# ACT's roots, rows and parts reordered at the end of the first gather, with the first row groups split inside the gather's last two turns

### What is the reference?

```python
h = jnp.maximum(_layernorm(x, axis=-1), 0.0)
x = x + _L0_gnn_ref(edge_index, h, edge_type_8, L0_gnn_weight, L0_gnn_h_bias, L0_gnn_loop_weight)
h = jnp.maximum(_layernorm(x, axis=-1), 0.0)
x = x + _L1_gnn_ref(h, src, dst, ...)
# the first step of _L1: msum = segment_sum(h[src], dst, num_segments=n)
```

### What was edited?

On ACT, the roots of all five groups used to stand ahead of the first group's rows. Now the root of group k + 1 stands ahead of the rows and part 1 of group k, and part 2 of group k - 1 follows. On DVE, the split of all five groups used to stand behind the gather. Now the rest of group 0 is made before turn 24; part 3 of group 0 and the rest of group 1 are made before turn 25; the other steps of the split follow the gather, interleaved with the scales and the last new `x`. The wait for the folded weights moves ahead of turn 24.

```diff
@@ ACT @@
             S = L["tm"]
-            for k in range(TI):
+
+            def root(k):
                 act.wait_ge(ln_var, 2 + k)
                 act.activation(std[:, some_of(k)], std[:, some_of(k)], ACT.Sqrt).then_inc(ln_std, 1)
...
                 for T_ in range(T)[some_of(k)]:
                     act.activation(H[:, T_, 0:D], x[:, T_, :], ACT.Relu, bias=nmr[:, T_:T_ + 1],
                                    scale=rstd[:, T_:T_ + 1]).then_inc(S["kept"], 1)
-
-            def split(ready):
-
-                def second(i):
-                    act.wait_ge(ds["rest"], i + 1)
-                    act.activation(part(1, 1, some_of(i)), rest(i), ACT.Copy).then_inc(ds["part2"], 1)
-                for i in range(TI):
-                    ready(i)
-                    some = some_of(i)
-                    act.activation(part(1, 0, some), H[:, some, 0:D], ACT.Copy).then_inc(ds["part1"], 1)
-                    if i:
-                        second(i - 1)
-                second(TI - 1)
-
-            def rows_h_kept(i):
-                rows_h(i)
-                act.wait_ge(L["tm"]["kept"], (i + 1) * UN)
-            split(rows_h_kept)
+                act.wait_ge(S["kept"], (k + 1) * UN)
+                act.activation(part(1, 0, some_of(k)), H[:, some_of(k), 0:D], ACT.Copy).then_inc(ds["part1"], 1)
+
+            def second(k):
+                act.wait_ge(ds["rest"], k + 1)
+                act.activation(part(1, 1, some_of(k)), rest(k), ACT.Copy).then_inc(ds["part2"], 1)
+            root(0)
+            for k in range(TI - 2):
+                root(k + 1)
+                rows_h(k)
+                if k:
+                    second(k - 1)
+            rows_h(TI - 2)
+            root(TI - 1)
+            second(TI - 3)
+            rows_h(TI - 1)
+            second(TI - 2)
+            second(TI - 1)
@@ DVE @@
-            def split(between):
-
-                def third(i):
-                    ve.wait_ge(ds["part2"], i + 1)
-                    ve.tensor_tensor(part(1, 2, some_of(i)), rest(i), part(1, 1, some_of(i)), ALU.subtract).then_inc(ds["part3"], 1)
-                for i in range(TI):
-                    some = some_of(i)
-                    ve.wait_ge(ds["part1"], i + 1)
-                    if i > 1:
-                        ve.wait_ge(ds["part3"], i - 1)
-                    ve.tensor_tensor(rest(i), H[:, some, 0:D], part(1, 0, some), ALU.subtract).then_inc(ds["rest"], 1)
-                    between(i)
-                    if i:
-                        third(i - 1)
-                third(TI - 1)
+            def first_rest1(k):
+
+                ve.wait_ge(ds["part1"], k + 1)
+                w(ve, ds["part3"], k - 1)
+                ve.tensor_tensor(rest(k), H[:, some_of(k), 0:D], part(1, 0, some_of(k)), ALU.subtract).then_inc(ds["rest"], 1)
+
+            def third1(k):
+
+                ve.wait_ge(ds["part2"], k + 1)
+                ve.tensor_tensor(part(1, 2, some_of(k)), rest(k), part(1, 1, some_of(k)), ALU.subtract).then_inc(ds["part3"], 1)
...
                     ve.wait_ge(acc_done, first_round(0) + 16 * i)
                     new_x(i - FIRST_X)
+                    if i == FIRST_X + 2:
+                        ve.wait_ge(fo["out"], FOLDED)
+                    if i > FIRST_X + 2:
+                        third1(i - FIRST_X - 3)
+                    if i >= FIRST_X + 2:
+                        first_rest1(i - FIRST_X - 2)
             rounds(0, D, "sum", beside_sum, turns=RI)
+            third1(TI - 4)
             new_scales(TI - 2)
             new_x(TI - 1)
+            first_rest1(TI - 3)
+            third1(TI - 3)
+            new_scales(TI - 1)
+            for k in (TI - 2, TI - 1):
+                first_rest1(k)
+                third1(k)
...
-            ve.wait_ge(fo["out"], FOLDED)
-            split(lambda k: new_scales(TI - 1) if k == 0 else None)
             for a, row in enumerate((biasB, biasC)):
```

### Where does the old version spend its time?

How to read it: one execution, slowest core, us unless ns; L and a number is a source line. 1 busy time by engine, 2 the same in 40 slices (tenths; PEclk the granted TensorE clock), 3 DMA queues, 4 the chain that set the end, 5 groups by cost and what they waited for, 6 DMA issues and landing times.

```text
span 2826.9 us, 32362 instructions
## 1 busy us (share of the span) xinstructions
PE 2006.9 (71%) x10926; PEld 1294.1 (46%) x10926; DVE 1620.8 (57%) x2929; ACT 540.1 (19%) x1100; POOL 1518.3 (54%) x1487
## 2 busy tenths in 40 slices
PE   3988555555770999872799999988999516446465
PEld 2544233344320878531344444434888305334354
DVE  7791376664344778315777777756021655656654
ACT  1333223332211633220000000012001211001100
POOL 0005787777776333127777777730001677777763
PEclk9999855556885999996899999999999657777787
DMA  3223646666445789336777777743333334444452
GB/s 116 113 89 120 219 130 173 165 163 168 143 131 133 277 291 334 126 127 197 223 231 223 223 224 224 223 114 115 102 101 109 93 102 132 144 150 125 147 132 86
DMA packets 245586, 454.97 MB, mean 161 GB/s; under 512 B 118028, under 2 KB 148244, under 8 KB 238641
## 3 DMA queue, kind: packets, MB, share of 16 engines
q0 software_dynamic: 88016, 283.11, 33.7%
q1 hardware_dynamic: 63646, 111.60, 11.5%
q10 hardware_dynamic: 93764, 58.28, 6.8%
HBM read 358.46 MB, written 94.48 MB: 160 GB/s over the span
## 4 chain that ended last, share of the span: by engine, by line
PE 31%; POOL 9%; DVE 5%; DMA 5%; issue 4%; DVEq 1%; ACT 0%; SPq 0%; ACTq 0%
PE ps_o L1369 14%; POOL G L786 9%; PE ps_o L1417 5%; DMA G<-table,idx 4%; PE ps_T L1349 3%; PE ps_T L1352 3%; PE ps_T L1417 2%; DVE acc L1750 2%; DVE H L2164 1%; DVE acc L1756 1%; DVE acc L1786 1%; PE ps_m L1453 1%; PE ps_T L1494 1%; PE ps_o L1475 1%; DMA G<-table_hp,idx 1%
## 5 line engine op out<-in xcount | busy, mean ns | idle before, releaser
L786 POOL DMA_INDIRECT G<-table,idx x832 | 850.0, 1022 | 258.6 <-issue 216.3
L1756 DVE TENSOR_TENSOR acc<-acc,G 128x256 f32 (+1 forms) x832 | 465.6, 560 | 313.4 <-DMA G<-table,idx 182.7
L786 POOL DMA_INDIRECT G<-table_hp,idx x416 | 440.6, 1059 | 166.4 <-issue 81.9
L1369 PE MATMUL ps_o<-x,wreg 128*128 128x512 bf16 x1875 | 410.7, 381 | 4.0 <-DVE x L2023 4.0
L1750 DVE SCALAR_TENSOR_TENSOR acc<-G,wt,acc 128x256 f32 x416 | 201.5, 484 | 216.6 <-DMA G<-table,idx 150.1
L1369 PEld LDWEIGHTS ps_o<-x,wreg 128*128 128x128 bf16 x1875 | 184.0, 98 | 234.6 <-issue 15.2
L1417 PE MATMUL ps_o<-acc,G 128*128 128x256 bf16 x1700 | 265.6, 274 | 0.0
L718 POOL DMA_INDIRECT table<-H,node_of x25 | 24.0, 961 | 319.0 <-ACT H L1116 318.7
L1196 PE MATMUL ps_o<-wreg,tile_T 128*128 128x512 f32 x400 | 180.9, 606 | 0.0
L1245 PE MATMUL ps_o<-wreg 128*128 128x100 bf16 x588 | 117.8, 370 | 87.8 <-DVE wreg L1867 87.8
L1417 PEld LDWEIGHTS ps_o<-acc,G 128*128 128x128 bf16 x1700 | 167.4, 98 | 20.3
(11 more groups left out here) (295 smaller groups left out, 3001.6 us busy)
## 6 DMA issues: line engine op xcount, KB each, us to landing
table<-G ACTq DMA_DIRECT2D x25, 1024.0 KB, 3.9
wreg<-adj_ranked SPq DMA_DIRECT2D x63, 384.0 KB, 4.5
G<-table,idx POOLq DMA_INDIRECT x832, 2.9
adj<-wreg ACTq DMA_DIRECT2D x13, 800.0 KB, 5.4
adj_ranked<-G SPq DMA_DIRECT2D x25, 416.0 KB, 7.8
G<-adj_ranked SPq DMA_DIRECT2D x25, 416.0 KB, 3.1
wreg<-adj_ranked SPq DMA_DIRECT2D x25, 416.0 KB, 5.4
adj<-acc ACTq DMA_DIRECT2D x12, 800.0 KB, 5.9
```

What stands on the lines that cost most here:

```text
L786: po.indirect_dma_start(out=gathered(width, h, u), out_offset=None, in_=table, in_offset=bass.IndirectOffsetOnAxis(ap=idx[:, kind, r:r + 1 ...
L1369: mm = pe.matmul(sum_bank(j, t)[:, :], piece_of(m, n, z - a)[:, b, (t - a) * P:(t - a + 1) * P], set_part(SETS[j][n - 1 - b], k), start=b ...
L1756: return ve.tensor_tensor(view[:, t, :], view[:, t, :], row, ALU.max if kind == "max" else ALU.add)
```

### How fast was the old version?

| what | us |
|---|---|
| median of 3 runs | 2830.98 (2829.22 to 2836.01) |
| the profiled execution's own time | 2828.99 |
| its span | 2826.9 |
| PE busy | 2006.9 (71%) |
| DVE busy | 1620.8 (57%) |
| POOL busy | 1518.3 (54%) |
| ACT busy | 540.1 (19%) |

### What was predicted before the run?

It took the DMA-bound gather, then PE idle 80.5 us until part 3 of group 0, as bounds. The split chain's 9.6 us carried through: 2831.0 - 9.6 = 2821.4 us, 8 times in 10 between 2815 and 2829.

### Faster or slower?

The kernel needs nearly the same time, 0.34% less.

| what | before | after |
|---|---|---|
| median, us | 2830.98 | 2821.31 |
| lowest and highest of 7 runs, us | 2827.53 to 2836.01 | 2819.32 to 2824.29 |
| the profiled execution's own time, us | 2828.99 | 2819.32 |
| its span, us | 2826.9 | 2817.3 |

The ratio after to before is 0.9966, with a 95% interval of 0.9955 to 0.9978. The time fell by 9.7 us, 0.34%.

A forecast was written before the change was run, and what follows sets the result against it.

The forecast's parts named there:

- PE's first wait passes from part 3 of group 0 to the first block: Dense product's start: with part 3 of group 0 made before turn 25, PE first waits for the first adjacency block.
- PE starts about 10 us earlier: Dense product's start on PE: near 909 instead of 919.2, where part 3 of group 0 ended before.
- the 3 to 4 us that the prediction had estimated: First adjacency block: estimated transfer time after POOL's issue, before PE can start.
- 1.135 for both: POOL's first block issue: possible only after the last addition; one issue takes 1.135 us.
- An early start alone would not last: Dense product: only four blocks have buffers; POOL's later issues wait for ACT's counts, 32.1 us.
- The chain of the split ends 21.5 us after the last addition: Split behind the gather: passes, scales, new x and waits take about 21.5 us, ending near 925.7, 9.6 us earlier.
- the 6 us that it gave to DVE's waits for ACT: Split chain behind the gather: some 6 us of DVE waiting for ACT, whose pass takes 1.27.
- The passes on DVE inside the gather cost nothing at its end: Gather before turns 24 and 25: three extra DVE passes, 4.5 us in all, none of it expected at the end.
- All later stages follow in series: Everything after the split: the 9.6 us carry through to the kernel's end, 2831.0 to 2821.4 us.
- both halves of the edit earn the gain together: Dense product: PE starts about 10 us earlier, and the shortened split chain moves ACT's counts 9.6 us earlier.

### Why was the prediction right?

The main cause: ACT no longer does the rows and part 1 of the first groups behind the last root, which has to wait for the end of the gather. Before, ACT did them for all five groups after that root, that is after the last addition, and began to count adjacency blocks only 29.5 us after that addition (933.73 - 904.22). With three groups' rows and part 1 done during the gather it begins after 19.4 us (920.40 - 900.96). POOL may refill a block buffer only when the block in it is counted, so it issues the fifth block 22.2 us after the last addition instead of 32.3, and the dense product moves with it. With ACT's new order alone, and DVE as before, the kernel took 2817.55 us (ratio 0.9952, 0.9936 to 0.9969), no slower than with the whole change (2821.31 us; 0.9966, 0.9955 to 0.9978). With the whole change but the counts held back to 27.7 us after the last addition, it took 2828.42 us (0.9997, 0.9987 to 1.0006), and nearly all of the gain was gone.

PE's earlier start has a share in it. With the whole change but PE's first dense matmul held back to 16.9 us after the last addition (1.9 us later than before the change), the kernel took 2826.81 us (0.9988, 0.9977 to 0.9999), so early counts alone do not bring the whole gain. Of the 9.4 us by which the first copy of the dense result comes sooner, counted from the last addition, that trace keeps 5.5 (136.5 - 131.0), and the trace with the counts held back keeps 2.3 (136.5 - 134.2).

Point by point:

- **PE's first wait passes from part 3 of group 0 to the first block, and PE starts about 10 us earlier (near 4.8 us after the last addition).** Right, if 0.7 us optimistic. It started 5.5 us after it (906.49 - 900.96) instead of 15.05. From the end of POOL's first block issue to PE's start it was 3.2 us, within the 3 to 4 us that the prediction had estimated; the issue began 0.8 us after the last addition and took 1.55 us, where the prediction had 1.135 for both.
- **An early start alone would not last, since only four blocks have buffers and the others wait for ACT's counts.** Right, and shown: with the counts held back PE used its four blocks, waited 10.23 us for the fifth, and the kernel was no faster than before by more than the interval.
- **The chain of the split ends 21.5 us after the last addition instead of 31, 9.6 us earlier.** Right. The last part 3 ended at 922.02, 21.1 us after the last addition; before, it was 31.1 (935.35 - 904.22). The terms as the prediction wrote them add up to 21.2 and not 21.5; the 6 us that it gave to DVE's waits for ACT measured 6.4 (1.33 + 3.69 + 1.34).
- **The passes on DVE inside the gather cost nothing at its end.** Right to within a microsecond. Behind the passes ahead of turn 25, seven additions ran back to back, and the last nine waited 0.84 to 1.36 us each for DMA again. From the new x of group 0 to the end of the last addition it is 88.8 to 89.0 us in the three traces with these passes inside the gather and 88.0 and 88.5 in the two without, so a cost of about half a microsecond is not ruled out.
- **All later stages follow in series, so the 9.6 us carry through.** It came out so: 9.7 us in the medians. Single traces show this only roughly. From the first copy to the end of the span it is 1786.2 us before and 1789.3 after, and 1785.1 to 1790.6 in all five traces. Runs of one kernel spread over 5 to 13 us, so 3 us more or less in one trace cannot be put down to the change.

That 9.6 and 9.7 us lie so close is in part luck: the interval of the ratio allows 6.2 to 12.7 us.

Where the prediction gave too much weight: it let both halves of the edit earn the gain together. The half that moves three of DVE's passes into the gather's turns brings PE's start from 8.9 to 5.5 us after the last addition, and this does not reach the end. The fifth block comes no sooner for it (counting began after 18.0 us with ACT's order alone and 19.4 with the whole change, and the block was issued after 21.3 and 22.2 us), so PE only waits longer for blocks later: 1.39 us in all with ACT's order alone, 4.56 with the whole change.

Nor does the chain of the split need that half. Before, DVE waited 12.1 us for ACT between its split passes:

```profile
L1823 DVE TENSOR_TENSOR acc<-H 128x1280 f32<-128x1280 f32 x5 | 7.5, 1492 | 12.1 <-ACT H L1022 12.1
```

With ACT's order alone this wait was 0.26 us, and the last part 3 ended 19.6 us after the last addition (923.04 - 903.45) though all ten passes stood behind the gather, sooner than the 21.1 us of the whole change. The whole change puts part 3 of groups 1 and 2 ahead of the last scales on DVE, and ACT's rows of the last group, which need those scales, begin 10.3 us after the last addition instead of 8.6. The intervals of the two kernels' ratios overlap, so whether the DVE half costs anything in the time is not settled; no run here shows that it gains.

### What carries over to other kernels?

When the consumer of a stage has a few buffers filled ahead, look for what releases the next buffer, not only for what the first operation waits for: an engine that sits at 19% can hold that release in its program order. An operation that waits for the end of a stage (here the last root) should not stand ahead of work of earlier groups that is ready. A start moved ahead of the point where supply runs out turns into waiting later. It may even cost more than it gives if the waits are long enough for the clock to fall: here the whole change started PE 3.4 us earlier than ACT's order alone, and PE waited 3.2 us more (0.9 us of which the fifth block's later issue can explain) and lost some 1.3 us more to the lower clock.

### What did the runs show of the hardware?

The longer waits of PE for a block cost more than their length. PE's granted clock in the kernel after, in stretches of 3 us (PE busy us, matmuls, granted clock in parts of full speed, share of DMA, GB/s):

```profile
928.00:931.00 3.00, 3.00 (x30) 1.00 1.04 348
931.00:934.00 3.00, 0.62 (x6) 1.00 0.94 357
934.00:937.00 3.00, 1.66 (x11) 0.81 1.03 431
937.00:940.00 3.00, 3.00 (x19) 0.62 1.01 405
940.00:943.00 3.00, 3.00 (x30) 1.00 0.76 302
```

The same view of the kernel with ACT's new order alone (DVE as before), around its wait of 1.39 us:

```profile
934.00:937.00 3.00, 2.67 (x25) 1.00 1.01 412
937.00:940.00 3.00, 1.94 (x18) 1.00 1.00 420
940.00:943.00 3.00, 3.00 (x30) 1.00 0.94 348
```

After the wait of 3.72 us the clock fell for a while from full (2.4 GHz) towards half (1.2 GHz), and PE took 19 matmuls where it takes 30 at full clock; after the waits of 0.84 and 1.39 us it stayed at full. In the kernel before, a wait of 2.90 us did the same as the one of 3.72: the granted clock of 949 to 952 us was 0.52, with 16 matmuls. The Trainium skill, in "TensorE: Matmul & The Clock Gate", section "HAM oscillation — how this bites in real kernels", describes a matmul kernel that waits for DMA between its bursts and starts each next burst cold. The traces here agree for the waits of 2.90 and 3.72 us (granted clock down to 0.52 and 0.62); behind the waits of 0.84 and 1.39 us the next matmuls ran at the full clock (1.00).

This closes the sum. Beside the kernels before and after, the table has three more: ACT's new order alone, with DVE as before; the whole change with PE's first dense matmul held back until part 3 of group 3 is made; and the whole change with ACT's counts held back behind DVE's bias parts. Take for each the time from the last addition to the first copy of the dense result, less PE's start, less the later waits for blocks, and less what the lower clock took (an estimate: the share not granted times PE's busy time, over the 3 us stretches from 904 to 961 us). All in us:

| kernel | to first copy | PE's start | waits for blocks | lower clock | what is left |
|---|---|---|---|---|---|
| before | 136.5 | 15.05 | 4.62 | 4.2 | 112.7 |
| after | 127.1 | 5.53 | 4.56 | 4.2 | 112.8 |
| ACT's order alone | 125.7 | 8.92 | 1.39 | 2.9 | 112.4 |
| PE held back | 131.0 | 16.94 | 0 | 2.0 | 112.1 |
| counts held back | 134.2 | 5.37 | 11.99 | 4.2 | 112.7 |

What is left is the product's own work at full clock, the same within 0.7 us in five kernels. It explains why the kernel with PE held back, which starts its product 11.4 us later than the kernel after, reaches the first copy only 4.0 us later: it was spared 4.56 us of waits and 2.2 us of lower clock, and the rest is within that spread.

The first block's landing is a second figure. The timeline of POOL after the change, the first block's issue:

```profile
901.75 1.55 POOL L732 DMA_INDIRECT G<-adj,node_of  x1 [7.39 <-DVE acc L1757]
```

The block landed 4.6 us after this issue began, 3.1 us after its end at 903.30, and PE, which waited for that block alone, starts at 906.49. The block has 416 KB. By the fit in the Trainium skill, "DMA: Bandwidth & Descriptors", section "Anatomy of one DMA — SWDGE (gpsimd) path", about 2.0 us and the bytes at 436 GB/s, it would be 3.0 us, an estimate. The 3.1 us behind the issue come near it; counted from the start of the issue the trace has 1.6 us more. The fifth block, issued at 923.17 when the DMA share was 0.21 (922 to 925 us), landed after 4.0 us. Blocks issued among other transfers took longer: the sixth, issued at 926.07 behind an attribute load and among the blocks' own stores (DMA share 1.04 in 928 to 931 us), landed after 9.1 us, and over 895 to 945 us the median from issue to landing was 8.7 us.
